# Mixture's first group prepared inside the attention's slots, last group's final rows in two pairs

**Profile.** One profiled execution on the slowest core, in us unless ns is written; L12 is line 12 of the kernel. 1 busy time (PEld: TensorE's weight loads), 2 busy tenths in 40 slices (PEclk: granted clock), 3 DMA queues, 4 the chain that ended last, 5 costly groups with the idle time before them and its releaser, 6 DMA issues.

```text
span 975.6 us, 18078 instructions
## 1 busy us (share of the span) xinstructions
PE 902.7 (93%) x7536; PEld 668.0 (68%) x7536; DVE 446.3 (46%) x1362; ACT 346.8 (36%) x636; POOL 214.2 (22%) x227
## 2 busy tenths in 40 slices
PE   5989989989999989999988999995899999999995
PEld 5868767856566535787767778873567767677673
DVE  4675667545442432656554555663221520522313
ACT  0254556623333121555543444442213122222211
POOL 7252354360002000333243433421000000000000
PEclk9999989999999957999999999997799999999998
DMA  9560000000000000000000000000000000000000
GB/s 289 169 232 15 1 2 1 2 1 1 0 1 1 1 0 1 2 1 2 2 1 1 2 2 2 1 2 1 1 1 1 17 1 1 17 1 1 17 1 16
DMA packets 8557, 19.75 MB, mean 20 GB/s; under 512 B 3026, under 2 KB 5969, under 8 KB 8222
## 3 DMA queue, kind: packets, MB, share of 16 engines
q1 hardware_dynamic: 6258, 16.77, 5.2%
q0 software_dynamic: 1088, 1.09, 0.5%
q10 hardware_dynamic: 1132, 0.76, 0.3%
HBM read 17.20 MB, written 1.55 MB: 19 GB/s over the span
## 4 chain that ended last, share of the span: by engine, by line
PE 55%; issue 33%; DVE 7%; ACT 3%; POOL 1%; POOLq 0%; DVEq 0%; ACTq 0%
PE bank L1682 6%; PE bank L1527 4%; PE bank L1263 4%; PE bank L1445 3%; PE bank L1457 3%; PE bank L1619 3%; PE bank L1542 3%; PE bank L1607 2%; PE bank L1657 2%; PE bank L1342 2%; PE bank L1633 2%; PE bank L1677 2%; PE bank L1664 1%; PE bank L1266 1%; PE bank L1331 1%
## 5 line engine op out<-in xcount | busy, mean ns | idle before, releaser
L1493 PEld LDWEIGHTS bank<-w_m,work 128*126 128x126 f32 x768 | 124.2, 188 | 9.7 <-issue 9.7
L1485 PE MATMUL bank<-xt,w_m 64*128 64x504 f32 x576 | 129.3, 598 | 0.0
L1493 PE MATMUL bank<-w_m,work 128*126 128x192 f32 x768 | 129.3, 328 | 0.0
L1249 ACT ACTIVATE work<-bank,w_mb 128x504 f32<-128x504 f32 x96 | 60.0, 677 | 193.4 <-PE bank L1485 193.4
L1485 PEld LDWEIGHTS bank<-xt,w_m 64*128 64x128 f32 x576 | 55.0, 190 | 61.8 <-issue 61.8
L980 DVE SCALAR_TENSOR_TENSOR work<-bank,pe_,work 126x192 f32<-126x192 f32 x64 | 23.7, 413 | 152.2 <-PE bank L1493 152.1
L407 POOL TENSOR_TENSOR rstd<-var,halves 126x4 f32<-126x4 f32 x4 | 4.0, 1007 | 282.2 <-DVE var L442 282.2
L305 POOL TENSOR_TENSOR zstd<-zvar,halves 126x12 f32<-126x12 f32 x16 | 36.6, 2286 | 97.5 <-DVE zvar L926 97.5
L299 POOL TENSOR_SCALAR_AFFINE_SELECT work<-work 126x1512 f32<-126x1512 f32 x16 | 24.5, 1529 | 122.6 <-ACT work L1184 122.6
L1184 ACT ACTIVATE work<-bank 126x1512 f32<-126x1512 f32 x32 | 45.8, 1430 | 11.6 <-PE bank L1619 11.6
L1263 PE MATMUL bank<-p_sb,work 128*128 128x196 f32 x192 | 37.4, 346 | 9.8 <-DVE work L486 9.8
(11 more groups left out here) (277 smaller groups left out, 1718.7 us busy)
## 6 DMA issues: line engine op xcount, KB each, us to landing
w_m<-m_w SPq DMA_DIRECT2D x2, 2304.0 KB, 20.7
work<-tokw SPq DMA_DIRECT2D x3, 960.0 KB, 10.4
p_sb<-p SPq DMA_DIRECT2D x3, 768.0 KB, 17.2
out<-stream SPq DMA_DIRECT2D x4, 378.0 KB
w_f<-f_w SPq DMA_DIRECT2D x2, 576.0 KB
vec<-vecs SPq DMA_DIRECT2D x1, 850.5 KB
p_sb<-p SPq DMA_DIRECT2D x3, 256.0 KB, 11.5
w_x<-x_w SPq DMA_DIRECT2D x2, 384.0 KB
```

The source lines that it names most:

```text
L1249: nc.scalar.activation(hid[:, f, :], bank[:, 2 + 4 * (pair % 2) + f % 2, 0:GT], ACT.Relu, bias=w_mb1[:, e, f:f + 1]).then_inc(S("n_hid"), 1)
L1485: ins = mm(bank[:, 2 + 4 * (pair % 2) + h, 0:GT], w[rows, c, p, :], xt3[rows, c, :], start=(c == 0), stop=(c == NH - 1))
L1493: ins = mm(bank[0:T, 4 + t // 2, t % 2 * D:(t % 2 + 1) * D], hid[:, f, t * T:(t + 1) * T], w[:, f, :], start=(f == 0), stop=(f == FC - 1))
```

**Starting point.**

| | us |
|---|---|
| time, median of 3 runs (lowest, highest) | 982.58 (980.79, 992.41) |
| the profiled execution: its own time | 977.34 |
| the profiled execution: span of the trace | 975.6 |
| TensorE matmul busy (share of the span) | 902.7 (93%) |
| VectorE busy | 446.3 (46%) |
| ScalarE busy | 346.8 (36%) |
| GpSimd busy | 214.2 (22%) |

**Computes.**

```python
def _L1_ffn_ref(src, frac, Wq, ..., b2):
    Q, K, V = (src @ W.T + b split into 12 heads of 16)
    logits = gamma * _zscore_last(Q @ K.T * scale, T)
    attn = softmax(logits) @ V
    x = _layernorm(src + attn @ Wo.T + bo, ln1_g, ln1_b)
    gate_scores = softmax(x @ Wg.T + bg)
    top2_val, top2_idx = jax.lax.top_k(gate_scores, 2)
    combine = (one_hot(top2_idx, E) * top2_val[..., None]).sum(axis=-2)
    h = relu(einsum('btd,edf->ebtf', x, W1) + b1)      # E = 4 experts, F = 768
    y = einsum('ebtf,efd->ebtd', h, W2) + b2
    ff = einsum('ebtd,bte->btd', y, combine)
    return _layernorm(x + ff, ln2_g, ln2_b)            # h = h + this
```

**Patch.** The rows of group 0 are normalised by VectorE in slot 9 of the second attention and written doubled in slots 10 and 11, into another buffer (`pairs`, in `fbuf`; all groups use it). For that, mean and variance of each four batches are taken in slots 5, 9, 13 and 17, and their inverse deviations a slot later. TensorE transposes two batches of group 0 at the end of slot 14 and two at the end of slot 15; at the end of slot 16, ahead of the last batch's output projection in slot 17, it does group 0's gates and the first hidden pair of expert 0. The pair after that waits for the last residual, since it uses its bank. In the last group, the last expert's sums, the moments, the normalisation and the final add go in two pairs of batches, with a transfer for each.

```diff
         xt3 = sb("xt3", [128, NH, GT])
+        pairs = fbuf[0:T, 0:2 * G * D].rearrange("p (t c r d) -> p t c r d", t=G, c=NH, r=2)
...
-            for g in range(NG):
-                sp.wait_ge(S("final"), G * g + G)
-                sp.dma_start(out[G * g:G * g + G].rearrange("b t d -> t b d"), stream[:, G * g:G * g + G, :]).then_inc(S("out_done"), 16)
-            sp.wait_ge(S("out_done"), 16 * NG)
+            for b, n in ((0, G), (G, G), (2 * G, G), (3 * G, 2), (3 * G + 2, 2)):
+                sp.wait_ge(S("final"), b + n)
+                sp.dma_start(out[b:b + n].rearrange("b t d -> t b d"), stream[:, b:b + n, :]).then_inc(S("out_done"), 16)
+            sp.wait_ge(S("out_done"), 16 * (NG + 1))
...
             return (0 if k == NG - 1 else 4) + t // 2
+        def mixture_bank(g, t):
+            return (4, 7)[t % 2] if g == 0 else t % 2
...
                 standard_slot(s - LEAD)
-            inverse_deviation(T, B)
-            with pool.Fori(0, NG) as g:
+                if s - LEAD in (6, 10, 14):
+                    inverse_deviation(T, G, s - LEAD - 6)
+            inverse_deviation(T, G, B - G)
+            for g in range(NG - 1):
                 pool.wait_ge(S("m_var"), g + 1)
                 nc.gpsimd.tensor_tensor(rstd[:, 0:G], var[:, 0:G], halves[:, 0, 0:G], ALU.pow).then_inc(S("m_rstd"), 1)
+            for p in range(2):
+                pool.wait_ge(S("m_var"), NG + p)
+                nc.gpsimd.tensor_tensor(rstd[:, 2 * p:2 * p + 2], var[:, 2 * p:2 * p + 2], halves[:, 0, 0:2], ALU.pow).then_inc(S("m_rstd"), 1)
...
-            def doubled(shift, r):
-                nc.vector.tensor_tensor(twice[:, :, :, r, :], xs[:].rearrange("p t (c d) -> p t c d", d=HK),
+            def doubled(shift, r, dst=twice):
+                nc.vector.tensor_tensor(dst[:, :, :, r, :], xs[:].rearrange("p t (c d) -> p t c d", d=HK),
                                         vec[:, shift, :].rearrange("p (c d) -> p c d", d=HK).unsqueeze(1).to_broadcast([T, G, NH, HK]),
...
-            def doubled_tokens(g, scale, shift):
+            def mixture_rows(g):
+                dve.wait_ge(S("rstd_ready"), ready[g])
                 dve.wait_ge(S("n_xs"), 2 * (NG + g))
...
                 done(ins)
-                done(nc.vector.tensor_tensor(xs[:], xs[:], vec[:, scale, :].unsqueeze(1).to_broadcast([T, G, D]), ALU.mult))
+                done(nc.vector.tensor_tensor(xs[:], xs[:], vec[:, V_N1G, :].unsqueeze(1).to_broadcast([T, G, D]), ALU.mult))
+            def mixture_pairs(g, r):
                 dve.wait_ge(S("n_xtmm"), G * (NG + g))
-                doubled(shift, 0)
-                doubled(shift, 1)
+                doubled(V_N1B, r, pairs)
...
+            ready = []
             for s in range(FILL, B + 2 + LEAD):
...
                     deviations(T, G, 1e-5, s - G - 1)
-                standard_slot(s - LEAD)
+                q = s - LEAD
+                standard_slot(q)
+                if q in (5, 9, 13, 17):
+                    stats[0] += G
+                    ready.append(deviations(T, G, 1e-5, q - 5))
+                if q == 9:
+                    mixture_rows(0)
+                if q in (10, 11):
+                    mixture_pairs(0, q - 10)
             dve.wait_ge(S("g_sum"), B)
-            counted_norms()
-            def expert_sums(g, e):
-                for t in range(G):
+            def expert_sums(g, e, ts=range(G)):
+                for t in ts:
                     dve.wait_ge(S("n_y"), 2 * NG + 16 * g + (4 * e + (t | 1) + 1))
...
                         dve.wait_ge(S("m_acc"), 16 * g + (4 * e + t - 3))
-                    start = twice[:, t, :, 0, :] if e == 0 else acc[:, t, :].rearrange("p (c d) -> p c d", d=HK)
+                    start = pairs[:, t, :, 0, :] if e == 0 else acc[:, t, :].rearrange("p (c d) -> p c d", d=HK)
                     y = bank[0:T, 4 + t // 2, t % 2 * D:(t % 2 + 1) * D]
...
                 if g + 1 < NG:
-                    doubled_tokens(g + 1, V_N1G, V_N1B)
+                    mixture_rows(g + 1)
+                    mixture_pairs(g + 1, 0)
+                    mixture_pairs(g + 1, 1)
                 expert_sums(g, 2)
-                expert_sums(g, 3)
-                dve.wait_ge(S("m_acc"), 16 * g + 16)
-                for t in range(G):
+                if g < NG - 1:
+                    expert_sums(g, 3)
+                    final_moments(g, range(G))
+                    final_rows(g, range(G), g + 1)
+                else:
+                    for p in range(2):
+                        expert_sums(g, 3, range(2 * p, 2 * p + 2))
+                        final_moments(g, range(2 * p, 2 * p + 2))
+                    for p in range(2):
+                        final_rows(g, range(2 * p, 2 * p + 2), g + 1 + p)
+                dve.wait_ge(S("final"), G * g + G)
+            def final_moments(g, ts):
+                dve.wait_ge(S("m_acc"), 16 * g + 12 + ts[-1] + 1)
+                for t in ts:
                     ins = nc.vector.bn_stats(st[:, t, :], acc[:, t, :])
                 done(ins)
-                moments(T, G, 1e-5, done).then_inc(S("m_var"), 1)
-                dve.wait_ge(S("m_rstd"), g + 1)
-                for t in range(G):
+                moments(T, len(ts), 1e-5, done, ts[0]).then_inc(S("m_var"), 1)
+            def final_rows(g, ts, n):
+                dve.wait_ge(S("m_rstd"), n)
+                for t in ts:
                     ins = nc.vector.tensor_scalar(acc[:, t, :], acc[:, t, :], mean[:, t:t + 1], rstd[:, t:t + 1], ALU.subtract, ALU.mult)
                 done(ins)
-                done(affine(acc, T, G, V_N2G, V_N2B))
-                for t in range(G):
+                done(affine(acc[:, ts[0]:ts[-1] + 1, :], T, len(ts), V_N2G, V_N2B))
+                for t in ts:
                     nc.vector.tensor_tensor(stream[:, 4 * g + t, :], stream[:, 4 * g + t, :], acc[:, t, :], ALU.add).then_inc(S("final"), 1)
-                dve.wait_ge(S("final"), G * g + G)
-            doubled_tokens(0, V_N1G, V_N1B)
             for g in range(NG):
...
-            def doubled_tokens(g):
-                for t in range(G):
+            def doubled_tokens(g, ts=range(G)):
+                for t in ts:
                     act.wait_ge(S("n_xtmm"), B + G * g + t + 1)
-                    nc.scalar.copy(xt3[:, :, t * T:(t + 1) * T], bank[:, t % 2, 0:NH * T].rearrange("p (c t) -> p c t", c=NH)).then_inc(S("n_xt"), 1)
+                    nc.scalar.copy(xt3[:, :, t * T:(t + 1) * T], bank[:, mixture_bank(g, t), 0:NH * T].rearrange("p (c t) -> p c t", c=NH)).then_inc(S("n_xt"), 1)
...
+            def expert_hidden(g, e, f):
+                pair = FP * (E1 * g + e) + f // 2
+                act.wait_ge(S("n_hmm"), FP * NG + pair + 1)
+                nc.scalar.activation(hid[:, f, :], bank[:, 2 + 4 * (pair % 2) + f % 2, 0:GT], ACT.Relu, bias=w_mb1[:, e, f:f + 1]).then_inc(S("n_hid"), 1)
...
                 causal_slot(s)
-                standard_slot(s - LEAD)
+                q = s - LEAD
+                standard_slot(q)
+                if q in (14, 15):
+                    doubled_tokens(0, (2 * q - 28, 2 * q - 27))
+                if q == 16:
+                    expert_hidden(0, 0, 0)
+                    expert_hidden(0, 0, 1)
...
                         nc.scalar.activation(lg[:, :, 0:E1], lg[:, :, 0:E1], ACT.Exp).then_inc(S("m_exp"), 1)
-                    for f in range(FC):
-                        pair = FP * (E1 * g + e) + f // 2
-                        act.wait_ge(S("n_hmm"), FP * NG + pair + 1)
-                        nc.scalar.activation(hid[:, f, :], bank[:, 2 + 4 * (pair % 2) + f % 2, 0:GT], ACT.Relu, bias=w_mb1[:, e, f:f + 1]).then_inc(S("n_hid"), 1)
+                    for f in range(2 if E1 * g + e == 0 else 0, FC):
+                        expert_hidden(g, e, f)
                 if g + 1 < NG:
...
-            doubled_tokens(0)
             for g in range(NG):
...
                     for c in range(NH):
-                        ins = nc.tensor.transpose(bank[:, t % 2, c * T:(c + 1) * T], twice[:, t, c, :, :].rearrange("p r d -> p (r d)"), ident[0:T, 0:T])
+                        ins = nc.tensor.transpose(bank[:, mixture_bank(g, t), c * T:(c + 1) * T], pairs[:, t, c, :, :].rearrange("p r d -> p (r d)"), ident[0:T, 0:T])
                     ins.then_inc(S("n_xtmm"), 1)
+            def gates(g):
...
+                ins.then_inc(S("m_logits"), 1)
...
                 causal_slot(s)
-                standard_slot(s - LEAD)
+                q = s - LEAD
+                standard_slot(q)
+                if q in (14, 15):
+                    pe.wait_ge(S("g_prod"), B)
+                    doubled_tokens(0, (2 * q - 28, 2 * q - 27))
+                if q == 16:
+                    pe.wait_ge(S("late_in"), 16 * len(late))
+                    gates(0)
+                    hidden_pair(w_m1[:, 0], 0, 0)
             def mixture_slot(g):
-                pe.wait_ge(S("n_xt"), B + G * g + G)
...
```

(32 more changed lines are left out.)

**Predicted.** TensorE was taken to bound the kernel; 8.0 us from the hole (15.3 less 3.1, 0.5, 1.2 and 2.5), 2 of clock and 1.5 at the end made 11.5 us: 971 us, 964.5 to 977 with 8 chances in 10.

**Effect.** The edit saved 1.3% of the run time.

The changed kernel takes 970.37 us (median of 4 executions, 966.68 to 972.56), the kernel before 984.27 us (median of 4, 980.79 to 992.41). The ratio is 0.9868, with a 95% interval of 0.9823 to 0.9914: about 13 us, or 1.3%, faster. The profiled execution took 969.88 us, with a span of 968.1 us.

What follows compares the result with a forecast made beforehand.

Steps and rivals of the forecast that it cites:

- the hole between attention and mixture: Last output projection to first hidden product: the 15.3 us gap goes, except 3.1, 0.5 and 1.2 us staying on the path.
- The clock: Around the handover: denser work shortens the halved-clock stretch, so part of gates and first pair runs at full clock, 2 us.
- The full slots: Attention slots: VectorE has 1.02 us idle; slot 9's moments, normalising and gain, 3.4 us, cost TensorE some 2.5 us.
- The end: Last sums to last transfer, 7.8 us: half of the rows handled earlier takes 1.5 us off.
- The strongest way to the other side: Slot 9: VectorE's insertions stop TensorE, halving its clock for some 20 us; about 986 us, no separate chance given.

**Why the prediction was right.**

The prediction was 971 us: 10.5 us from the hole between attention and mixture, 2.0 of clock and 1.5 at the end, less 2.5 given back in the full slots, 11.5 us in all. Measured were 970.37 us and a ratio of 0.9868; the parts of the two traces behind the first added instruction give 13.1 us. The mechanism came out as forecast; one term, the clock, was met with luck.

- **Main cause: TensorE no longer waits for the mixture's preparation.** Before, it stood idle for 15.77 us between batch 11's statistics and the second hidden pair; in the changed kernel it is 5.91 us, over the same 240 matmuls: 9.86 us less. The 10.5 forecast are not all waits: they were counted from the last projection to the mixture's first product, and part of them are transposes that ran at half clock before. Together with the 2.0 for the clock they make 12.5, against 12.95 measured from batch 11's statistics to the second pair's ReLU. That the hole is set by the chain of moments, inverse deviation, normalising and doubling, and not by TensorE, was shown by giving TensorE 6.76 us of other work inside it in the kernel before: the gap from the last projection to the first transpose was 9.24 us, against 9.23. That the preparation's place does it, and not the new order of gates and first pair, was shown by putting these two back behind the projection: 5.89 us of idle time, against 5.91 in the changed kernel.
- **The clock** was taken as 2.0 us. Those 240 matmuls took 3.09 us less of TensorE's time, at a mean granted clock of 0.83 in place of 0.68 (of the two levels, 1.2 and 2.4 GHz, more of the stretch ran at the higher). That this term has the right size is in part luck: with gates and first pair put back behind the projection and the waits just as short, both traced executions needed 30.9 us for the same matmuls, at 0.58, which is 4.0 more than before; yet ten executions of that kernel have a median of 971.13 us. So what the change does to the clock on the whole is open. It is the smaller part all the same: work for TensorE of the changed kernel's size, put into the kernel before without the earlier preparation, gained only 0.5% (interval 0.2 to 0.9%), though in nine of its ten executions the mean granted clock was 0.960 to 0.967, as high as the changed kernel's 0.959 to 0.965.
- **The full slots** were to pay 2.5 us. They paid 1.78, all of it in slot 9, where moments, normalising and gain stand together: TensorE waits 1.71 us there. The moments of slot 5 and the doublings of slots 10 and 11 cost nothing: the slots behind them are as long as before (9.40, 9.39 and 8.62 us, against 9.40, 9.40 and 8.61). With the normalising in slot 7, the gain in slot 8 and the moments of slot 13 moved to slot 16, the 1.78 us went; that kernel took 962.91 us, but of the 7.5 us to the changed kernel the traces show only 3.1 behind batch 3. So the term was over-sized by 0.7: the cluster in slot 9 took 3.15 us (627.36 to 630.51), not 3.4, and 1.37 of it found room, not only the 1.02 us of idle time ahead of a slot's first maximum.
- **The end** was to give 1.5 us and gave 1.93; with this part of the change alone, the time from the last weighed sums to the end fell from 11.80 to 9.91 us.
- **The strongest way to the other side** did not come: that VectorE's insertions would stop TensorE in slot 9 for long enough to halve its clock in mid-attention. TensorE stopped for 1.71 us, and the granted clock was 1.00 from 620 to 640 us.

The sum came out 1.6 us low, because the three gains together were under-sized by 0.9 and the cost over-sized by 0.7.

**What to carry to other kernels.**

Where one stage of a kernel drains into the next, look for what the next one needs from batches that were finished long before: here the last residual of group 0 was final in slot 5, twelve slots before its preparation began, and only the moments taken over all batches at once tied them to the last one. Put such preparation into the full slots in pieces no larger than the helper engine's idle time there: a piece of 0.9 us cost nothing, a cluster of 3 us cost 1.8. To tell waits from clock, cut both traces at the same events and compare busy and idle time over the same number of matmuls.

**What was not expected of the hardware.**

- **The clock falls at different times in executions of the same instructions.** In the drain of the kernel before, it fell near 669.4 us, 12.3 us after batch 11's statistics, and with only the end of the last group changed 12.4 us after them; with unused work for TensorE added in slots behind that, so that the instructions up to that point are the same, it fell 0.8 us after them, in two kernels. Over the kernels without added work, the same 240 matmuls of the handover took 22.8 to 30.9 us of TensorE's time, at mean clocks of 0.88 to 0.58, and the parts that the change doesn't touch moved by up to 10.5 us (582.75 to 593.27 us until batch 3's statistics). The Trainium skill, on the page "TensorE: Matmul & The Clock Gate" (section "What's actually happening"), says that the number of matmuls at the lower clock when a kernel starts is run-variable for one and the same kernel. These traces show such a spread for the moment at which the clock falls. The same section of the Trainium skill puts the penalty of the ramp under 1% of a typical kernel's span. Here the handover alone moved by 7.1 us, 0.7% of the span, between two kernels whose waits there are equal.
- **A busy TensorE did not always get its clock back.** With unused products on 64 of the rows added to the kernel before, six in slots 15 to 17 and sixteen behind the last projection, it was, in one execution, busy for 40 of 40 us (680 to 720 us) at a granted clock of 0.50, from 697.03 us on with nothing but these products; in another the mean clock of the whole span was 0.972 in place of 0.93, so this isn't so each time. In the kernel before, the clock came back near 696.7 us, some 11 us after transposes, gates and paired products on both halves of the rows had begun at 685.91.
